# Router logits and attention denominators as four column tiles of 32 tokens each

### What is the reference?

```
x = x + long_convolution(norm(x))     # short conv, gates, FFT filter
x = x + ffn(norm(x))                  # router 1
x = x + linear_attention(norm(x))     # 16 heads of 8, causal
x = x + ffn(norm(x))                  # router 2, same weights
```

```
logits  = h @ gate_w                          # (4096, 128) @ (128, 8)
top_id  = argmax(logits); score = sigmoid(max(logits))
routed  = expert[top_id](h * score);  shared = swiglu(h)
```

```
z_t   = sum of k_s for s <= t                 # running sum of the keys
den   = sum over the head's features of q_t * z_t
y_t   = (q_t @ S_t) / (den + 1e-6)
```

### What was edited?

Each of the two matmuls is replaced by four, one for every 32 tokens of its 128. The stationary tile is then 128 rows by 32 columns, and its output goes to 32 partitions, those where the 32 tokens stood before. The streamed operand is the same for all four, and the inputs and the place and form of the results don't change. Only the last matmul of a group signals, as before.

```diff
@@ gate(k), TensorE
                 for j in range(PAIR):
-                    last = mm(pe, logits_bank[m][:, j * E:(j + 1) * E], normed_all[:, k * PT + j * P:k * PT + (j + 1) * P],
-                              gate_sb)
+                    for c in range(P // HC):
+                        at = k * PT + j * P + c * HC
+                        last = mm(pe, logits_bank[m][c * HC:(c + 1) * HC, j * E:(j + 1) * E],
+                                  normed_all[:, at:at + HC], gate_sb)
                 last.then_inc(e_logits, 1)
@@ att_den(i, r), TensorE
                 for t in range(AT):
-                    last = mm(pe, bank[2][:, 2 * P + t * HEADS:2 * P + (t + 1) * HEADS], qz[:, r, t * P:(t + 1) * P],
-                              head_of)
+                    for c in range(P // HC):
+                        at = t * P + c * HC
+                        last = mm(pe, bank[2][c * HC:(c + 1) * HC, 2 * P + t * HEADS:2 * P + (t + 1) * HEADS],
+                                  qz[:, r, at:at + HC], head_of)
                 last.then_inc(a_den_mm, 1)
```

### Where does the old version spend its time?

The page is one execution under the profiler, slowest core; times in us unless marked ns, Lnnn a source line. Parts: engine busy times, 40 slices in busy tenths (PEclk is TensorE's granted clock), DMA queues, the critical chain, the costliest instruction groups (busy, mean ns, idle before and its releaser), DMA issues.

```text
span 546.5 us, 13051 instructions
## 1 busy us (share of the span) xinstructions
PE 480.6 (88%) x3852; PEld 375.7 (69%) x3852; DVE 368.9 (68%) x1178; ACT 261.1 (48%) x671; POOL 342.8 (63%) x458
## 2 busy tenths in 40 slices
PE   3989999896998899993899999998786998999980
PEld 1668778775665899972566766665575665899960
DVE  6598999588666666544776876866456666666633
ACT  3553455023443455533776676675323543455530
POOL 4454676358883266653998888888537884366640
PEclk9999999897999899997999999999677999999995
DMA  8999999961111233315000000000001111223219
GB/s 272 323 228 195 197 193 187 198 115 40 44 45 46 63 88 91 89 40 154 2 2 2 2 1 3 2 2 2 1 7 34 41 45 47 76 84 93 81 52 296
DMA packets 49666, 47.57 MB, mean 87 GB/s; under 512 B 4186, under 2 KB 45019, under 8 KB 49470
## 3 DMA queue, kind: packets, MB, share of 16 engines
q1 hardware_dynamic: 44320, 35.90, 30.0%
q0 software_dynamic: 4544, 9.35, 5.0%
q10 hardware_dynamic: 734, 1.50, 0.8%
HBM read 17.86 MB, written 28.87 MB: 86 GB/s over the span
## 4 chain that ended last, share of the span: by engine, by line
PE 73%; DVE 6%; issue 6%; ACT 5%; POOL 5%; DMA 3%; SPq 1%; DVEq 0%; ACTq 0%; POOLq 0%
PE bank L781 66%; PE bank L297 2%; PE bank L859 2%; PE bank L791 1%; DMA scores_odd<-routed 1%; ACT scores_odd L1184 1%; DMA residual<-x 1%; ACT wide L1184 1%; DMA routed<-row_out,row_token 1%; DVE prod L1529 1%; ACT k_tok L1184 1%; PE bank L1132 1%; POOL routed L660 1%; POOL spect_y L692 1%; POOL sorted_rows L648 1%
## 5 line engine op out<-in xcount | busy, mean ns | idle before, releaser
L660 POOL DMA_INDIRECT routed<-row_out,row_token x78 | 74.5, 956 | 69.8 <-DVE row_token L1571 53.6
L781 PE MATMUL bank<-row_in_t,row_weights 128*128 128x128 f32 x624 | 85.1, 280 | 1.4 <-issue 1.1
L781 PEld LDWEIGHTS bank<-row_in_t,row_weights 128*128 128x128 f32 x624 | 77.0, 194 | 3.3 <-issue 2.7
L648 POOL DMA_INDIRECT sorted_rows<-rows,place x64 | 62.9, 982 | 20.9 <-issue 13.6
L781 PE MATMUL bank<-wide,weights_sb 128*128 128x512 f32 x128 | 59.6, 603 | 0.5 <-DVE residual L1809 0.5
L1184 ACT ACTIVATE wide<-bank 128x512 f32<-128x512 f32 x56 | 30.6, 592 | 50.3 <-PE bank L791 33.5
L1228 ACT ACTIVATE row_silu<-bank 128x256 f32<-128x256 f32 x78 | 30.0, 384 | 48.5 <-PE bank L781 47.3
L1563 DVE TENSOR_SCALAR row_weights<-experts 128x512 f32 x78 | 33.9, 434 | 27.5 <-issue 23.7
L781 PE MATMUL bank<-experts,row_act 128*128 x312 | 49.3, 282 | 0.0
L1555 DVE TENSOR_TENSOR row_act<-row_silu,bank 128x256 f32<-128x256 f32 x78 | 32.8, 420 | 22.0 <-ACT row_silu L1228 13.3
L781 PE MATMUL bank<-normed_t,weights_sb 128*128 128x256 f32 (+1 forms) x112 | 41.6, 502 | 0.9 <-ACT normed_t L1184 0.9
(11 more groups left out here) (184 smaller groups left out, 1102.0 us busy)
## 6 DMA issues: line engine op xcount, KB each, us to landing
sorted_rows<-zeros SPq DMA_DIRECT2D x1, 17028.0 KB, 97.8
row_in<-sorted_rows SPq DMA_DIRECT2D x78, 64.5 KB
rows<-routed SPq DMA_DIRECT2D x8, 256.0 KB, 4.9
scores_odd<-routed SPq DMA_DIRECT2D x8, 256.0 KB, 5.2
out<-residual SPq DMA_DIRECT2D x8, 256.0 KB, 4.7
routed<-row_out,row_token POOLq DMA_INDIRECT x78, 2.2
tables_sb<-tables SPq DMA_DIRECT2D x1, 1024.0 KB, 9.2
experts<-rt_gate SPq DMA_DIRECT2D x1, 1024.0 KB, 18.8
```

The costliest lines, as they stand in the source:

```text
L648: pool.indirect_dma_start(sorted_rows, bass.IndirectOffsetOnAxis(ap=place[:, t:t + 1].bitcast(U32), axis=0), rows[:, t, :], None).then_inc ...
L660: pool.indirect_dma_start(routed, bass.IndirectOffsetOnAxis(ap=row_token[:, r:r + 1].bitcast(U32), axis=0), row_out[:, r, :], None).then_i ...
L781: return pe.matmul(out_, lhsT, rhs, start=start, stop=stop, **kw)
```

### What were the times without the change?

| | us |
|---|---|
| median of 3 runs | 550.89 |
| profiled execution, span from first to last instruction | 546.5 |
| TensorE busy with matmuls (PE) | 480.6 |
| TensorE's weight loads (PEld, beside PE) | 375.7 |
| VectorE (DVE) busy | 368.9 |
| POOL busy | 342.8 |
| ScalarE (ACT) busy | 261.1 |
| mean granted TensorE clock | 0.947 of full |

### What was expected?

TensorE's path was taken as the bound, the edited matmuls paying for stationary loads. Denominators 1.65 + 0.22, steady logits 2.64 and router starts 0.33 + 0.66 + 0.33 gave 5.8 us: 550.89 − 5.8 = 545.1 us, range 542.8 to 550.0.

### Did it help?

Change in run time: -1.2%.

| | before, us | changed, us | ratio, 95% interval |
|---|---|---|---|
| first timing, medians of 4 runs each | 550.87 | 543.83 | 0.9884 [0.985, 0.9918] |
| again, medians of 17 and 6 runs | 549.88 | 542.92 | 0.9857 [0.9814, 0.99] |
| forecast | 550.89 | 545.1 | 0.9895 |

The change makes the kernel about 1.3% faster, 7 us by the medians, where 5.8 were forecast. The ratios are estimates with an interval of their own and not quotients of the medians (those are 0.9872 and 0.9873); by them it is 6.4 and 7.9 us. In every series the runs more than 1.5% above the kernel's fastest are left out of medians and ratios. The kernel before spreads widely (543.6 to 555.8 us over all 23 runs of one series, 544.2 to 550.2 in another), so single runs say little, and small differences are read from steps in the traces.

What follows compares the result with a forecast made beforehand.

Steps and rivals of the forecast that it cites:

- The pass: Both edited matmuls on TensorE: a round of four column groups takes 0.03 us at best, 0.11 at worst; 0.03 taken.
- Rival (a): Both edited pieces: column passes take turns at 0.027 us, a round 0.11 us; +4.7 us, 555.6; 12%.
- The switch: TensorE at changes of tile shape: the next load starts 0.08 us before the old work's end.
- Denominators: Attention loop, per sequence: the scores' loads start 0.11 us earlier; 15 at full clock 1.65 us, sixteenth at half clock 0.22.
- Logits: Routers, per pair: the next work's load comes 0.33 us earlier; with rounds of 0.11, a loss of 0.23 us.
- Which stand on the path: Which gains count: denominators 1.65 and 0.22, steady logits 2.64, router one's start 0.33, router two's 0.66 and 0.33 us.
- router one's pair 1: Logits pair at router one's start, leading through ScalarE's copy and POOL's first sends to TensorE's restart at 132.49: 0.33 us.
- The covers: POOL's sends and row loads before the row tiles might be late next: 2.1 us of room in router one, 1.3 in two.
- Rival (b): Routers: POOL's sends and the loads behind them swallow the router gain; only 3.2 us left, 547.7; 13%.
- The sum: Whole kernel: 1.65 + 0.22 + 2.64 + 0.33 + 0.66 + 0.33 = 5.8 us gained, 545.1 us.
- the frame: Profiled span 546.5 us against median run 550.89: the 4.4 us between lie outside the span and stay unchanged.

Runs made afterwards that it cites:

- den_stream_128: Changed kernel, but the denominators stream 128 columns in place of 16 and VectorE reads every eighth; 547.37 us, ratio 0.9938.
- the clear first: SP's queue issues the zero fill of `sorted_rows` ahead of the experts' loads; kernel before so reordered 547.68 us, changed kernel so reordered 539.73 us.
- the norm's reordering: Kernel before, with VectorE's norm shift ahead of denominators, ScalarE's norm ahead of widening, TensorE's turning of normed tiles ahead of reciprocal; 543.93 us.
- tiles_of_64: Changed kernel with two column tiles of 64 tokens in place of four of 32, in both loops; 544.11 us, ratio 0.9946.
- after_norm_first: Changed kernel with three attention parts reordered: norm shift before denominators, norm before widening, turning of normed tiles before reciprocal; 537.26 us, 0.9782.

### Why was the prediction right, point by point?

**The pass** was right, and it was the point that decided the sign. It said a round of four column groups takes 0.03 us; the denominators' loads span 0.22 us (0.11 to the last load's start and 0.11 for the load, by the prediction's working, though its list of signs says about 0.25), the logits' 32 loads 0.35. Rival (a), turns at 0.11 us a round, and with it the floor of 25 ns that TensorE: Matmul & The Clock Gate of the Trainium skill (Back-to-back issue gap) puts under start-to-start, did not show: 32 passes with a start-to-start of 25 ns would need 0.8 us, and their loads span 0.35. Nor does the overhead of about 60 cycles for each matmul, which the Trainium skill's page TensorEngine Tiling (Instruction Overhead) names, show between passes in different column groups: 32 loads start within 0.24 us. Its advice against taking a tiling factor from a dimension that is already small was no bar: the split dimension is the 128 tokens, and the 8 streamed columns are what makes the round short, as `den_stream_128` shows from the other side (8.47 us a step with 128).

**The switch** was right: first loads 0.07 us ahead of the old work's end, both ways.

**Denominators.** TensorE's 0.11 us was right (0.10 measured), what reaches the loop was over-sized: 0.07. The prediction let the chain through VectorE and ScalarE gain as much as TensorE's next loads. But VectorE, idle for 1.92 us until then and released by TensorE, takes the denominators only 0.07 us earlier, and everything behind it moves by that: reciprocal, widening, norm, the transposes of L297. The term 15 x 0.11 = 1.65 should have been 12 x 0.07 + 0.10, about 1 us: the first step of the loop did not shorten between the two profiles (8.42 us in both), and the 0.10 is the last step at full clock, 7.81 to 7.70 us.

**Logits** in steady steps: 6.57 us against 6.89, 0.32 for 0.33 a pair.

**Which stand on the path.** Right for the steady pairs: from the first send to the second row tile (the second TensorE entry of L859, L861 in the changed kernel) it takes 178.66 − 122.57 = 56.1 us before and 180.07 − 125.83 = 54.2 after, 1.8 less where 1.3 was counted. The clock is in that number too. With the clear first in both kernels, where router one runs at half clock for the same 6.8 us, it is 178.66 − 122.53 = 56.1 and 177.21 − 122.35 = 54.9: 1.3 less, as counted. For router one's pair 1 the step "by way of POOL's first sends sets when TensorE restarts" held only for executions in which the clear is early: in the changed kernel's profile the send waited for the clear, and TensorE restarted at 135.08 and not 132.49. The page's row of the clear, 97.8 us to landing, was there to be read, and with the issue at 24 us it gives 121.7, less than a microsecond from the send. With the clear first in both kernels, the first send moves by 0.18 us (122.53 to 122.35), not 0.33.

**The covers.** The room of 2.1 us between the first rows' landing and TensorE was used up in that execution. The row of the changed kernel, TensorE's timeline:

```profile
178.69 0.30 PE L861 MATMUL bank<-tables_sb,row_in 128*128 128x128 f32 x1 [0.43 <-DMA row_in<-sorted_rows]
180.07 0.30 PE L861 MATMUL bank<-tables_sb,row_in 128*128 128x128 f32 x1 [1.08 <-DVE residual L1540]
```

Rival (b) shows itself here: the first row tile waits 0.43 us for the load. It cost nothing, since the second still waits for VectorE's sum, 1.08 us. So (b) was a near miss, not the case.

**The sum.** By steps the change is worth 1.0 + 8 x 0.32 + 0.2 + 0.7 + 0.3 + 0.2 = 5.0 us, the starts and the attention tail as the prediction counted them except for the 0.18. Measured are 6.4 [4.5, 8.3] in the first timing, 7.9 [5.5, 10.2] in the second. So the forecast (5.8) lies between the steps' sum and the measurement, and its closeness is partly luck: one term was too large, and something of 1.4 to 2.9 us may not have been in it (the first interval takes in 5.0, the second doesn't). What that is, is not settled. It goes with the clock. In the first group the mean clocks of the runs counted are 0.9446 for the kernel before (17 runs), 0.9419 with denominators only (11), 0.9513 with logits only (6), 0.9520 for the changed kernel (6) and 0.9497 for `den_stream_128` (12). Over the 46 counted runs of the kernel before in the three groups, 0.01 more of clock goes with 3.9 us less of time. By that my estimate for the changed kernel's 0.0074 is 2.9 us, enough for the rest. It isn't the logits' tiles alone: the norm's reordering without any change of tiles has 0.9488 (6 runs) against 0.9459 (15), and `tiles_of_64` 0.9472 (9) against 0.9459 (14). The profiles by themselves say less than that, since two with column logits, `after_norm_first` at 0.944 and `den_stream_128` at 0.945, are as low as most with full-width ones. What makes the granted clock higher in the one kernel than in the other, and whether it is the whole rest, was not separated by any run.

**A wrong reading of the frame.** The prediction took 4.4 us between span and median as lying outside the span. The runs with both numbers show 1.7 us (543.39 and 541.7). The profiled execution of before was thus one of about 548.2 us, and faster than the median by 2.7.

### What carries over to other kernels?

A full-width stationary tile with few columns to stream pays for its load, 0.11 us a pass here; four tiles of 32 columns in separate column groups load side by side in 0.03, and what it costs is 0.2 us for each change of tile shape that wasn't there. Count the passes against the changes of shape: eight passes gained 0.32 us, four gained 0.10, and with tiles of 64 columns four passes gained nothing. When two engines wait for the same work, read each one's own start before crediting it with the gain: here TensorE's next loads came 0.10 us earlier and VectorE's pickup only 0.07, and the loop followed VectorE. Then see whether other work can be put ahead of the wait: reordering three parts here was worth more than the denominators' tiles (0.19 us a step against 0.07).

### What did the runs show of the hardware that I had not expected?

Loads into four column groups start 7 ns apart and overlap wholly, with matmuls that stream little between them: 16 fp32 loads in 0.22 us, 32 in 0.35. A DMA of 17 MB that is issued once took 87.0 to 102.6 us in different executions when issued at 23 to 24 us, and 101.1 to 111.9 us when issued at 5 us; in the first place it landed from before to after the point at which it is needed (110.8 to 125.9 us).
